# A new order of the work ahead of the scan, an attention output that comes out turned, and eight tiles turned in two banks for q, k and v

**Profiler page.** The page is one execution under the profiler, slowest core; times in us unless marked ns, Lnnn a source line. Parts: engine busy times, 40 slices in busy tenths (PEclk is TensorE's granted clock), DMA queues, the critical chain, the costliest instruction groups (busy, mean ns, idle before and its releaser), DMA issues. The chain is left out here.

```text
span 4190.4 us, 70189 instructions
## 1 busy us (share of the span) xinstructions
PE 3859.1 (92%) x25872; PEld 3171.1 (76%) x25872; DVE 3484.5 (83%) x4401; ACT 2871.6 (69%) x5801; POOL 2355.2 (56%) x550
## 2 busy tenths in 40 slices
PE   6599999999999875999999999998699988989999
PEld 2399999999999742999999999997455545556666
DVE  5899999999999877999999999997777555644543
ACT  4899999999999537999999999995111123333332
POOL 0099999999999500999999999996000000000000
PEclk8799999999999986999999999999899999999999
DMA  2122222222222201222222222222100000010000
GB/s 90 34 56 55 56 56 55 56 55 55 55 55 55 76 22 39 56 55 55 56 55 55 56 55 56 55 55 70 46 1 1 1 11 1 1 41 11 11 11 10
DMA packets 107323, 177.32 MB, mean 42 GB/s; under 512 B 9360, under 2 KB 31504, under 8 KB 107152
## 3 DMA queue, kind: packets, MB, share of 16 engines
q1 hardware_dynamic: 107152, 175.44, 16.2%
HBM read 161.78 MB, written 13.63 MB: 42 GB/s over the span
## 5 line engine op out<-in xcount | busy, mean ns | idle before, releaser
L859 POOL TENSOR_TENSOR hc<-hst,cbc 128x2048 f32<-128x2048 f32 x512 | 2333.8, 4559 | 563.6 <-DVE hst L879 561.3
L879 DVE TENSOR_TENSOR_SCAN hst<-dA,hlast,dBu 128x512 f32<-128x512 f32 x2048 | 2431.4, 1260 | 13.3 <-PE dBu L768 9.2
L821 ACT ACTIVATE dA<-xd,a_neg 128x512 f32<-128x512 f32 x2048 | 1304.7, 708 | 0.0
L768 PE MATMUL dBu<-dg,duT 128*128 128x128 f32 x8192 | 1252.0, 275 | 0.0
L768 PEld LDWEIGHTS dBu<-dg,duT 128*128 128x128 f32 x8192 | 1078.9, 192 | 0.0
L776 PE MATMUL yT<-ident,hc 128*128 128x128 f32 x8192 | 979.9, 273 | 8.4 <-POOL hc L859 8.4
L776 PEld LDWEIGHTS yT<-ident,hc 128*128 128x128 f32 x8192 | 912.7, 141 | 9.3 <-POOL hc L859 9.3
L766 PE MATMUL dBu<-ident,dBT 128*128 128x128 f32 x4096 | 812.4, 280 | 79.2 <-DVE hst L879 45.9
L813 ACT ACTIVATE dBT<-duT,bT 128x512 f32<-128x512 f32 x1024 | 684.1, 715 | 131.8 <-PE dBu L768 130.9
L766 PEld LDWEIGHTS dBu<-ident,dBT 128*128 128x128 f32 x4096 | 490.2, 141 | 177.3 <-DVE hst L879 166.0
L1154 PE MATMUL psq<-wq,n1T 128*128 128x384 f32 x1024 | 349.3, 492 | 5.5 <-DVE q_acc L1309 5.5
(11 more groups left out here) (221 smaller groups left out, 2739.2 us busy)
## 6 DMA issues: line engine op xcount, KB each, us to landing
cbc<-c_dram SPq DMA_DIRECT2D x256, 512.0 KB, 4.9
u_dram<-u SPq DMA_DIRECT2D x8, 1024.0 KB, 4.5
ur<-u_dram SPq DMA_DIRECT2D x8, 1024.0 KB, 6.7
resid<-in_x SPq DMA_DIRECT2D x8, 512.0 KB, 7.6
w<-in_w SPq DMA_DIRECT2D x4, 1024.0 KB, 9.9
out<-resid SPq DMA_DIRECT2D x8, 512.0 KB, 2.9
wq<-in_qkv SPq DMA_DIRECT2D x6, 512.0 KB, 7.3
wmod<-in_wmod SPq DMA_DIRECT2D x1, 1536.0 KB, 6.8
```

The costliest lines, as they stand in the source:

```text
L768: last = nc.tensor.matmul(dst, duT[:, c * TPC + i, cols], dg[q][:, i - NC, :], start=True, stop=True)
L821: nc.scalar.activation(dA[k % 2][:, m, :], xd[:, m, c * BANK:(c + 1) * BANK], ACT.Exp, scale=a_neg[:, m, n:n + 1]).then_inc(s_dA, 1)
L859: nc.gpsimd.tensor_tensor(hc[w][:], hst[k % HR][:], cbc[r][:, w, :].unsqueeze(1) .to_broadcast([P, ND, BANK]), ALU.mult).then_inc(s_hc, 1)
L879: nc.vector.tensor_tensor_scan(hst[k % HR][:, m, :], dA[q][:, m, :], dBu[f][:, j, :], hlast[:, m, n:n + 1], ALU.mult, ALU.add).then_inc(s_ ...
```

**Timings so far.**

| what | value |
|---|---|
| median of three runs | 4191.75 us |
| the profiled execution | 4192.32 us |
| its span in the profile | 4190.4 us |
| mean granted clock of TensorE | 0.966 |
| TensorE busy | 3859.1 us (92%) |
| VectorE busy | 3484.5 us (83%) |
| ScalarE busy | 2871.6 us (69%) |
| GpSimd busy | 2355.2 us (56%) |

**Task.**

```python
# ahead of the scan
xm = (rmsnorm(modulate(layernorm(x))) @ W_in.T)[:, :512]
u = silu(conv1d_causal(xm, conv_w, 4 taps) + conv_b)          # 512 channels
dt, Bm, Cm = split(u @ W_x.T, [64, 128])
delta = softplus(dt @ W_dt.T + b_dt)
# the scan, one step for each token; h has 64 states for each channel
h = exp(delta * A) * h + (delta * u) * Bm;   y = h @ Cm
# then y * silu(z) @ W_out.T, added to x, and layernorm again: n1
rw = gating(n1)                                   # 8 weights for each token
q, k, v = (sum_e rw[:, e] * (n1 @ W_e) for W in (q_proj, k_proj, v_proj))
attn = softmax(causal(q @ k.T / sqrt(128))) @ v
x = n1_input + sum_e rw[:, e] * (attn @ o_proj[e])
# then layernorm and a mixture of 8 experts
```

**Change tried.** Ahead of the scan the normalised tiles are turned through two buffers instead of one, each chunk's input products follow its own transposes, and all four chunks are convolved one after the other, by pairs of channel blocks. The products for dt and for C are split, and the C products stand behind delta products. In the softplus ScalarE makes the next unit's exponentials between the second and the third square of a unit; VectorE's rectifications of the next unit and its product with u of the unit before stand between the multiply-adds. For q, k and v the first eight tiles are turned through two banks, and their logits come behind all eight. In attention the weighted values are computed with the operands swapped, so that they come out turned; the inverse sum is multiplied into the tile's eight gate weights (rwn) instead of the output, and the transposes are gone. dt_products and c_products are the two halves of x_products, keep_dt and keep_c those of keep_x, with unchanged waits and instructions. keep_normed and keep_turned read the buffers that the transposes write.

```diff
+ps_n = [ps_t, ps_x]
-            if i >= 2:
-                pe.wait_ge(s_cp, i - 1)
+            if i >= 4:
             for k in range(KC):
-                last = nc.tensor.transpose(ps_t[:, i % 2, k * P:(k + 1) * P],
+                last = nc.tensor.transpose(ps_n[i // 2 % 2][:, i % 2, k * P:(k + 1) * P],
...
     turn_normed(0)
-    turn_normed(1)
     pe.wait_ge(s_w, 16 * 3)
     in_products(0)
+    turn_normed(1)
+    in_products(1)
     turn_normed(2)
-    in_products(1)
+    in_products(2)
     turn_normed(3)
-    in_products(2)
-    x_products(0)
+    in_products(3)
+    dt_products(0)
+    delta_products(0)
+    delta_products(1)
+    c_products(0)
     turn_b(0)
-    delta_products(0)
-    in_products(3)
-    delta_products(1)
-    x_products(1)
+    dt_products(1)
+    delta_products(2)
+    c_products(1)
     turn_b(1)
-    delta_products(2)
+    delta_products(3)
     turn_du(0)
-    x_products(2)
+    dt_products(2)
+    delta_products(4)
+    turn_du(1)
+    c_products(2)
     turn_b(2)
-    delta_products(3)
-    turn_du(1)
-    delta_products(4)
+    delta_products(5)
     turn_du(2)
-    x_products(3)
+    dt_products(3)
+    delta_products(6)
+    turn_du(3)
+    c_products(3)
     turn_b(3)
-    delta_products(5)
-    turn_du(3)
-    delta_products(6)
+    delta_products(7)
     turn_du(4)
-    delta_products(7)
-    for v in range(5, NV):
-        turn_du(v)
+    turn_du(5)
+    turn_du(6)
+    turn_du(7)
...
-            act.wait_ge(s_cv, (c * TAPS + TAPS - 1) * ND + m + 1)
+            act.wait_ge(s_cv, (c * ND + m // 2 * 2) * TAPS + 2 * (TAPS - 1) + m % 2 + 1)
...
+    def factor(v, i):
+        k = v * NQ + i
+        if i == 0:
+            act.wait_ge(s_ex, v + 1)
+        if k >= 3:
+            act.wait_ge(s_d, (k - 3) // NQ * (NQ + 1) + (k - 3) % NQ + 1)
+            act.wait_ge(s_sq, k - 2)
+        nc.scalar.activation(square[k % 3][:], ex[v % 2][:], ACT.Square, bias=root[:, i:i + 1],
+                             scale=LOG1P[i][0]).then_inc(s_sq, 1)
 
     squares(0)
     squares(1)
     rms_root(0)
     squares(2)
     rms_root(1)
-    squares(3)
     keep_normed(0)
     rms_root(2)
+    squares(3)
     rms_root(3)
+    keep_in(0)
     keep_normed(1)
-    keep_in(0)
+    keep_in(1)
     keep_normed(2)
-    keep_in(1)
+    silu(0)
+    keep_in(2)
     keep_normed(3)
-    keep_in(2)
-    silu(0)
-    keep_x(0)
+    silu(1)
+    keep_in(3)
+    silu(2)
+    keep_dt(0)
+    decay_base(0)
+    factor(0, 0)
+    factor(0, 1)
+    decay_base(1)
+    factor(0, 2)
+    keep_c(0)
     keep_b(0)
-    keep_in(3)
-    silu(1)
-    soften(0)
-    soften(1)
-    silu(2)
-    soften(2)
-    soften(3)
     silu(3)
-    for v in range(4, NV):
-        soften(v)
+    factor(0, 3)
+    keep_dt(1)
+    for v in range(1, NV):
+        factor(v, 0)
+        factor(v, 1)
+        if v >= 2:
+            keep_du(v - 2)
+        if v % 2 and v < NV - 1:
+            keep_c(v // 2 + 1)
+            keep_b(v // 2 + 1)
+        if v in (2, 4):
+            keep_dt(v // 2 + 1)
+        if v + 1 < NV:
+            decay_base(v + 1)
+        factor(v, 2)
+        factor(v, 3)
     keep_du(NV - 2)
     keep_du(NV - 1)
...
+        for pair in range(0, ND, 2):
+            for k in range(TAPS):
+                for j in range(2):
+                    m, at = pair + j, (c * ND + pair) * TAPS + 2 * k + j
+                    src = xd[:, m, c * BANK + k:(c + 1) * BANK + k]
+                    if k == 0:
+                        dve.wait_ge(s_xm, c * ND + m + 1)
+                        nc.vector.tensor_scalar(u[:, m, chunk(c)], src, chan[:, m, 0:1], None,
+                                                ALU.mult).then_inc(s_cv, 1)
+                    else:
+                        dve.wait_ge(s_cv, at - 1)
+                        nc.vector.scalar_tensor_tensor(out=u[:, m, chunk(c)], in0=src,
+                                                       scalar=chan[:, m, k:k + 1], in1=u[:, m, chunk(c)],
+                                                       op0=ALU.mult, op1=ALU.add).then_inc(s_cv, 1)
...
+    def relu(v, j):
+        c, m0, x, _, _ = unit(v)
+        dve.wait_ge(s_ab, 2 * v + j + 1)
+        nc.vector.tensor_scalar(xd[:, m0 + j, chunk(c)], x[:, j, :],
+                                chan[:, m0 + j, TAPS + 1:TAPS + 2], 0.0,
+                                ALU.add, ALU.max).then_inc(s_rl, 1)
+
+    def times(v, i):
+        dve.wait_ge(s_sq, v * NQ + i + 1)
+        if v or i:
+            dve.wait_ge(s_d, v * (NQ + 1) + i)
+        nc.vector.scalar_tensor_tensor(out=poly[:], in0=square[(v * NQ + i) % 3][:],
+                                       scalar=LOG1P[i][2], in1=poly[:] if i else ex[v % 2][:],
+                                       op0=ALU.add, op1=ALU.mult).then_inc(s_d, 1)
+
+    def add_log(v):
+        _, _, _, delta, _ = unit(v)
+        dve.wait_ge(s_d, v * (NQ + 1) + NQ)
+        dve.wait_ge(s_rl, 2 * v + 2)
+        nc.vector.tensor_tensor(delta, delta, two(poly[:]), ALU.add).then_inc(s_d, 1)
+
+    def times_u(v):
+        c, _, _, delta, part = unit(v)
+        dve.wait_ge(s_us[c], 16)
+        dve.wait_ge(s_d, (v + 1) * (NQ + 1))
+        nc.vector.tensor_tensor(part, part, delta, ALU.mult).then_inc(s_du, 1)
+
     modulate(0)
     modulate(1)
     rms_mean(0)
@ -670,44 +721,29 @@
     rms_scale(0)
     rms_mean(1)
     modulate(3)
+    rms_mean(2)
     rms_scale(1)
-    rms_mean(2)
+    rms_scale(2)
     rms_mean(3)
-    rms_scale(2)
     rms_scale(3)
     dve.wait_ge(s_zero, 1)
-
-    def soften(v):
-        c, m0, x, delta, part = unit(v)
-        done = v * (NQ + 1)
-        for j in range(2):
-            dve.wait_ge(s_ab, 2 * v + j + 1)
-            nc.vector.tensor_scalar(xd[:, m0 + j, chunk(c)], x[:, j, :],
-                                    chan[:, m0 + j, TAPS + 1:TAPS + 2], 0.0,
-                                    ALU.add, ALU.max).then_inc(s_rl, 1)
-        dve.wait_ge(s_ex, v + 1)
-        for i in range(NQ):
-            dve.wait_ge(s_sq, v * NQ + i + 1)
-            if v or i:
-                dve.wait_ge(s_d, done + i)
-            nc.vector.scalar_tensor_tensor(out=poly[:], in0=square[(v * NQ + i) % 3][:],
-                                           scalar=LOG1P[i][2], in1=poly[:] if i else ex[v % 2][:],
-                                           op0=ALU.add, op1=ALU.mult).then_inc(s_d, 1)
-        dve.wait_ge(s_d, done + NQ)
-        dve.wait_ge(s_rl, 2 * v + 2)
-        nc.vector.tensor_tensor(delta, delta, two(poly[:]), ALU.add).then_inc(s_d, 1)
-        dve.wait_ge(s_us[c], 16)
-        dve.wait_ge(s_d, (v + 1) * (NQ + 1))
-        nc.vector.tensor_tensor(part, part, delta, ALU.mult).then_inc(s_du, 1)
-
-    convolve(0)
-    convolve(1)
-    convolve(2)
-    soften(0)
-    soften(1)
-    convolve(3)
-    for v in range(2, NV):
-        soften(v)
+    for c in range(CH):
+        convolve(c)
+    relu(0, 0)
+    relu(0, 1)
+    for v in range(NV):
+        times(v, 0)
+        if v:
+            times_u(v - 1)
+        times(v, 1)
+        if v + 1 < NV:
+            relu(v + 1, 0)
+        times(v, 2)
+        if v + 1 < NV:
+            relu(v + 1, 1)
+        times(v, 3)
+        add_log(v)
+    times_u(NV - 1)
...
+def turned(i):
+    return psq[:, RING - 1, :] if i < GT and i % 2 else psn
...
-        if i:
-            pe.wait_ge(s_cp, i)
+        if 0 < i - GT or 2 <= i < GT:
+            pe.wait_ge(s_cp, i if i > GT else i - 1)
         for k in range(KC):
-            last = nc.tensor.transpose(psn[:, k * P:(k + 1) * P], nb[i % GT][:, k * P:(k + 1) * P],
+            last = nc.tensor.transpose(turned(i)[:, k * P:(k + 1) * P], nb[i % GT][:, k * P:(k + 1) * P],
                                        ident[:])
...
     for i in range(GT):
         turn(i)
+    for i in range(GT):
         logits(i)
...
-at = [sb(ph, f"at{p}", [P, HD]) for p in range(2)]
+rwn = [sb(ph, f"rwn{p}", [P, NE]) for p in range(2)]
...
-pso = psum(ph, "a_pso", [P, BANK])
+pso = psum(ph, "a_pso", [P, P])
...
-            last = nc.tensor.matmul(pso[:, 0:HD], pT[i % 2][:, s, :],
-                                    va[:, (b * NT + s) * HD:(b * NT + s + 1) * HD],
+            last = nc.tensor.matmul(pso[:], va[:, (b * NT + s) * HD:(b * NT + s + 1) * HD],
+                                    pT[i % 2][:, s, :],
                                     start=(s == 0), stop=(s == r))
         last.then_inc(s_pv, 1)
-
-    def turn_output(i):
-        pe.wait_ge(s_o, i + 1)
-        nc.tensor.transpose(pso[:, HD:HD + P], at[i % 2][:], ident[:]).then_inc(s_t, 1)
...
-        if i >= 2:
-            turn_output(i - 2)
...
     def keep_output(i):
-        act.wait_ge(s_t, i + 1)
+        act.wait_ge(s_pv, i + 1)
         if i >= 2:
             act.wait_ge(s_m, (i - 1) * NP)
-        nc.scalar.activation(aT[i % 2][:], pso[:, HD:HD + P], ACT.Copy).then_inc(s_at, 1)
+        nc.scalar.activation(aT[i % 2][:], pso[:], ACT.Copy).then_inc(s_at, 1)
...
-    def scale_output(i):
+    def scale_gates(i):
```

(42 more changed lines are left out.)

**After the run.** The kernel now needs 1.3% less time.

The kernel takes 4135.9 us after the change (median of four runs, 4135.1 to 4136.74) against 4190.86 us before in the same comparison: 0.9869 times as long, 95% interval 0.9852 to 0.9886, or 55.0 us less. The prediction was 4139 us, with a range of 4116 to 4164.

What follows compares the result with a forecast made beforehand. VectorE was taken to set the time ahead of the scan, TensorE to be busiest in attention. Gains of 44 us (two sequences), 8 in attention and 1 in q, k, v sum to 53: 4139 us, range 4116 to 4164.

Steps and rivals of the forecast that it cites:

- Ahead of the scan, 22 us a sequence: Stage before the scan: 34 us of VectorE idle time, less 4 left and 8 of new waits, gives 22 us a sequence.
- holes in VectorE's work: Before the scan VectorE's work stays the same; its idle times, about 34 us a sequence, are what the change takes away.
- Interleaving the softplus units: Softplus before the scan: interleaving squares with the next unit's base takes most of 12.4 us idle time, all but 4.
- "7 to 8 us" of new waits: Before the scan: chunk 3's silu between squares of unit 0, and ScalarE waiting in order for C products, cost 7 to 8 us.
- 12 were forecast: VectorE waits left before the scan, per sequence: 4 us among the softplus units plus 8 us of new waits.
- silu's table load: Before the scan: chunk 3's silu with its table load sits between two squares of unit 0; no separate size given.
- Attention, 8 us forecast: Attention: removing 32 transposes and shortening VectorE's scaling (11.2 us before) to eight gates gains 8 us.
- price the removed transposes at their rows: Attention: turning the scaled output costs TensorE 9.5 us and a 2.8 us wait, which the change removes.
- q, k, v, 1 us forecast: q, k, v: two banks free ScalarE's copies, the 24.2 us of transpose waits change little, logits come in a lump: 1 us gained.

**Why the prediction was right in its sum, and where its terms were off.**

The kernel became faster by 55.0 us (4190.86 to 4135.9) where 53 were forecast. The main cause is that VectorE, which sets the time ahead of the scan, runs dry for less time there: the stage went from 167.8 to 144.5 us in the profile, for each of two sequences, 46.7 us of the span in all. VectorE idled for 40.2 us of the stage before (167.8 less 127.6 busy) and for 18.8 after (144.5 less 125.7). With this stage alone new, and everything behind the scans as before, the kernel took 4151.04 us, 39.4 less than before.

**Ahead of the scan, 22 us a sequence forecast, 23.3 measured.** The step that put it down to holes in VectorE's work holds. VectorE idled for 17.0 us ahead of the first rectification before, and not at all after. Two parts of the new order make the gain, and they are of one size. When only the last chunk's convolution (with its silu) was put back behind two softplus units, in a kernel that did each unit in one piece, the stage took 156.0 and 153.1 us instead of 144.2 and 140.0: 12.5 us a sequence on average, and 23.0 us of the kernel's time. The rest, from 167.8 to the mean of 154.6, is 13.2 us a sequence, and it is what the new lists of TensorE and ScalarE bring even so. That part was not cut down further in that kernel, but the trace shows its main piece. Before, ScalarE had the last chunk's copies and the silu of chunk 1 in its list ahead of the first |x|, which began at 97.38 us; TensorE had ended the product for it about 10 us earlier (1.98 us from 85.36). After, it begins at 81.13. With the convolution put back late, VectorE stalled for 3.2, 2.8, 1.4 and 1.7 us through the first two units, 9.1 in all, where it had stalled for 17.0, 2.8 and 2.4 us, 22.1 in all: 13.0 us less. Two smaller parts were taken back one at a time in the full change: the second pair of turning buffers is worth about 1.9 us a sequence (one pair: 146.3 and 146.5 us against 144.5), and the split of the C products from the dt products about 1.3 (joined: 145.6 and 145.9 us).

Part of the old hole was TensorE's clock. These are the dt products of chunk 0 before and after:

```profile
74.73 6.53 PE L410 MATMUL ps_d<-u,wx 128*128 128x512 f32 x8 [4.56 <-ACT u L521]
```

```profile
75.60 3.60 PE L411 MATMUL ps_d<-u,wx 128*128 128x512 f32 x8
```

The same eight instructions took 6.53 us behind an idle time of 4.56, at a mean granted clock of 0.56, and 3.60 us directly behind other products, at a granted clock of 1.00. That is 1.8 times as long, where its two levels, 1.2 and 2.4 GHz, are a factor of 2 apart. ScalarE's copy for the first delta product waited for them, so this accounts for some 2.9 us of the hole, an estimate from the two rows. In the stage as a whole the mean granted clock rose from 0.74 to 0.81. The Trainium skill, in "TensorE: Matmul & The Clock Gate", section "HAM oscillation — how this bites in real kernels", says that gaps in TensorE's work put it back to half rate; this trace agrees, by the two rows above. The idle time alone does not tell when: in the kernel with only this stage new, the dt products of chunk 1 stood behind an idle time of 3.60 us in both sequences and took 3.67 us in one and 6.26 in the other. The prediction had not looked at the clock.

**Interleaving the softplus units (the next unit's exponentials between the squares of this one) was said to take most of their 12.4 us of idle time, all but 4: the step is wrong, though its size nearly fits.** VectorE's idle time among the units fell from 12.4 us to 10.1. Of the 10.1, 6.9 are new waits, and 3.2 are left. But with the units in one piece and all else new, 7.6 and 3.4 us were left in the two sequences, new waits included, and the kernel took 4128.76 us, 7.1 less than with the interleaving. Convolving everything first is what removes the old idle time: when the last convolution went back between the units, in one piece as well, VectorE's stalls in sequence 0 from the first multiply-add on rose from 5.3 to 13.3 us. Interleaving has a good side, since operations of VectorE that don't need each other's result follow a little closer: 1.14 us from start to start (100.27 to 101.41) where the product with u follows the sum at 1.33 (109.82 to 111.15 before). A unit in steady state took 8.45 us (from 148.71 to 157.16) against 9.02 before (from 173.24 to 182.26). But it puts the next unit's exponentials, and whatever they wait for, ahead of the third square of this one. In unit 1 ScalarE waited 3.57 us for C products, until 102.63, and then made unit 2's base; VectorE meanwhile waited 1.6 and 3.2 us. Only part of the 7.1 us is that cost: in the profiles the stage differs by 0.3 us in sequence 0 and 4.5 in sequence 1, where TensorE's clock differs too, and the rest lies in unchanged code. Where TensorE made the first C products at full speed in both, the stage took 143.6 us interleaved and 140.0 with the units in one piece.

The "7 to 8 us" of new waits that the prediction did name were of the right kind and size: 2.1 us behind the silu of chunk 3, and the 1.6 and 3.2 behind the C products, 6.9 in all. That the sum came out is partly luck. A new 4.4 us wait for the transposes of chunk 1, which now stand behind the input products of chunk 0, was missed, so that 14.5 us of VectorE's waits were left where 12 were forecast. Against it stood what had not been counted: VectorE was busy for 125.7 us instead of 127.6, as its operations overlap more, and smaller waits shrank by 1.7 us.

The silu's table load, which the prediction named without a price, takes 1.28 us in the trace, and a second load of 1.28 us brings the other table back. The Trainium skill, in "ScalarE: Activation LUTs", section "What ACT_TABLE_LOAD costs", gives about 1283 ns for the load, which agrees, and about 1380 ns more for a drain, which this trace does not show: the silu behind the load at 91.61 begins at 92.91.

**Attention, 8 us forecast, 10.5 measured.** The step was to price the removed transposes at their rows, 9.5 us and a wait of 2.8, 12.3 in all. The direction is right, the price is not. With 32 transposes that wait for nothing put back, attention went from 313.7 to 317.0 us only, though their rows add up to 9.1 us, because the next product starts 0.11 us behind such a transpose and the rows overlap. So occupation is some 3.3 us of the 10.5, and the wait of 2.8 is gone as well. A third part was not in the prediction, the projections of the attention output. Before:

```profile
L1442 PE MATMUL psp<-wp,aT 128*128 128x512 f32 x256 | 134.9, 620 | 4.8 <-DVE hs L1533 3.4 <-ACT aT L1474 0.6
L1442 PEld LDWEIGHTS psp<-wp,aT 128*128 128x128 f32 x256 | 40.0, 191 | 44.2 <-issue 37.5 <-ACT aT L1474 6.7
```

and after:

```profile
L1479 PE MATMUL psp<-wp,aT 128*128 128x512 f32 x256 | 131.1, 607 | 5.3 <-DVE hs L1568 4.3 <-ACT aT L1509 0.4
L1479 PEld LDWEIGHTS psp<-wp,aT 128*128 128x128 f32 x256 | 40.2, 192 | 38.3 <-issue 37.6 <-ACT aT L1509 0.7
```

Their weight loads waited 6.7 us for ScalarE's copy of the turned output before and 0.7 after, since the copy no longer stands behind the scaling and the transpose, and the products took 3.8 us less. Together these three make 9.9 us. The third is read from the rows; no run took it back by itself.

**q, k, v, 1 us forecast, 4.4 measured.** The mis-sized term is the round of one tile, which the prediction did not add up. Before, one tile had to be turned, copied and multiplied for its logits before the next was turned, 2.02 us each, 16.1 in all, with 0.47 us of each spent waiting for the copy; after, tiles follow at 0.67 us and the logits take 6.83 us behind them, 11.7 in all. The waits for the copies, 3.8 us over the eight, are most of the 4.4.

**Not foreseen: the two output stages, whose code is unchanged, lost 2.0 and about 4.7 us.** The window from about the end of the second scan (start and end, length, busy time of PE, PEld, DVE, ACT and POOL with counts, granted clock, DMA share, GB/s) before:

```profile
2893.00:2981.40 88.40, 70.23 (x288) 48.02 (x288) 49.82 (x82) 13.23 (x22) 5.98 (x10) 0.92 0.19 60
```

after:

```profile
2848.00:2941.40 93.40, 74.44 (x289) 51.01 (x288) 50.15 (x83) 13.29 (x22) 6.28 (x10) 0.88 0.18 57
```

and with the units in one piece:

```profile
2844.00:2932.40 88.40, 69.65 (x299) 47.57 (x297) 51.22 (x84) 13.27 (x22) 7.36 (x10) 0.96 0.19 60
```

The windows are cut at round times and the third holds a little more of the scan. Measured from the first product of the output stage on TensorE (2904.17, 2860.20 and 2855.69 us) to the end of the stage, the same work took 77.2, 81.2 and 76.7 us, at a granted clock of 0.94, 0.88 and 0.95. The last 32 output products took 10.23 us in the full change and 7.17 before, in both cases behind a wait of 3.19 us. Without this, and with 0.7 us in the first scan, the change would have brought 63.0 us of span by the stages (46.7 ahead of the scan, 10.5, 4.4, and 0.8 and 0.6 at both ends) instead of 55.5. VectorE's busy time in the second is the same before and after (48.6 us) and TensorE's rose from 65.4 to 68.8 us, so the loss comes with the lower clock. The second output stage took 80.9 to 81.2 us in all five kernels with interleaved units, and 76.7 and 78.2 in the two with units in one piece; the first shows no such pattern (77.3 to 81.2, and 81.4 and 77.8). What decides whether the clock falls was not settled.

**What to carry to other kernels.**

When the engine that sets the time waits for a chain over three others, look for independent work that it does later and move it into the wait; here one convolution of 9.5 us, moved ahead of the first unit with its silu, was worth 12.5 us a sequence. Then order the other engines' lists by who needs the result first, and doubt interleaving in an in-order list: it saved half a microsecond a unit in VectorE's steady state and lost 0.3 to 3.6 us more than that a sequence in the first units. A loop that turns, copies and multiplies one tile at a time costs the round trip, not the busy time of its slowest engine. And a short matmul is to be priced by how much later the next one starts, not by its row: here 0.11 us against 0.28.

**What the runs showed of the hardware that was not expected.**

Moving work by some tens of microseconds changed the time of unchanged stages through TensorE's granted clock: the first output stage took 77.3 to 81.4 us in the profiles of all eight kernels (before, after and six others), with a granted clock of 0.94 at 77.3 and 0.88 at 81.4, and the second 76.7 to 81.2 us from its first product on TensorE, with a granted clock of 0.95 at 76.7 and 0.88 at 81.2. For a difference of under 10 us in a kernel like this the sum has to be read stage by stage, or part of a gain is credited to the wrong edit: of the 7.8 us of span between the units in one piece and the interleaved ones, 4.8 lie in the two stages that differ.

The rows of short matmuls overlap. Among 32 transposes of 128 by 128 with a mean row of 283 ns the next product started 0.11 us behind each start that was read, and the stage grew by 3.3 us for all of them, where their rows add up to 9.1.

On VectorE an operation of 1.22 us started 1.33 us behind the one whose result it waits for, and 1.14 us behind one whose result it doesn't need.
